# A fused adaLN, attention and mixture-of-experts kernel: loads on one queue, one mask product per bank, residual kept in PSUM, another top-2 chain, and a new split of the rotation work

### What does this kernel compute?

```python
mod = (silu(c) @ wmod).reshape(2, 6, 1, 128)           # c: 2 x 128, wmod: 128 x 768
sa, ca, ga, sb, cb, gb = (mod[:, i] for i in range(6))
ga = (2 * (ga >= 0) - 1) * maximum(abs(ga), 0.25)      # gb likewise
h = layernorm(x) * (1 + ca) + sa                       # x: 2 x 1024 x 128
q = rope(h @ Wq) * 64 ** -0.5                          # 16 heads of 64
k, v = split(h @ Wkv)                                  # one key and value head for all
k = rope(k)
x = x + ga * (softmax(causal(q @ k.T)) @ v @ Wo)
h = layernorm(x) * (1 + cb) + sb
probs = softmax(h @ gate_w.T)                          # 8 experts
w, sel = top_k(probs, 2)
x = x + gb * sum_e(comb[e] * (h @ expert_w[e].T + expert_b[e]))   # comb: w at sel, else 0
```

### Which lines change?

Loads: the packed first load is cut into c, the first part of wmod and wkv; all but the tiny c now go on SyncE's queue, in the order xo, wm0, x0, wq0, rope_q, wkv, rope_k0, wq1, and so on. The identity matrix is no longer loaded but made by GpSimd (iota) and VectorE (compare). GpSimd rotates queries (0,1), (1,0) and (1,1) instead of the last two. Six splits of probabilities on GpSimd become five and three unsplit (fp32) products become two. One mask product per PSUM bank covers all the quads in it. Each of the last block's output copies goes in two halves. The residual stays in PSUM through the second norm, VectorE does `h2T/1`, the gates take a shorter chain, and the router's exp runs on all eight logits beside the search for the two largest. All orders are new.

```diff
-UNSPLIT = {(0, 0), (1, 0), (2, 0)}
-SPLIT_BY_POOL = {(1, 1), (3, 3), (4, 0), (5, 0), (7, 1), (7, 3)}
+UNSPLIT = {(0, 0), (1, 1)}
+SPLIT_BY_POOL = {(2, 2), (4, 2), (6, 3), (7, 1), (7, 4)}
 KEYS_BY_POOL = {1}
-QUERIES_BY_POOL = {(1, 0), (1, 1)}
+QUERIES_BY_POOL = {(0, 1), (1, 0), (1, 1)}
...
-        warm/0/10@3 mod/0@2 warm/1/3@3 xT/2@2 warm/2/2@3 q/0/0@1 warm/3/1@3 q/1/1@3 q/0/1@0 xT/0@2 q/1/0@3
-        warm/4/2@2 kv/0@3 qT/0/0@2 qT/0/1@0 warm/5/2@1 kT/0@1 warm/6/2@2 xT/1@2 qT/1/0@3 scores/0/0@1 kv/1@2
...
+        warm/0/10@3 mod/0@3 warm/1/3@2 xT/2@1 warm/2/6@2 q/1/0@3 q/0/0@1 q/0/1@2 xT/0@0 warm/3/3@3 kv/0@0 mod/1@2
+        qT/0/0@1 kT/0@3 xT/1@2 warm/4/2@1 qT/0/1@1 kv/1@2 scores/0/0@0 warm/5/1@3 gates@2 scores/0/1@1 qT/1/0@3
...
     "pool": """
-        rstd/2 rstd/0 rstd/1 qrope/1/0 qrope/1/1 krope/1 norm/0/0 norm/0/1 norm/1/0 norm/2/0 norm/2/1 psplit/1/1
-        norm/3/0 vlow/1 norm/3/1 consts norm/4/0 norm/4/1 norm/4/2 scale/0 norm/4/3 psplit/3/3 psplit/4/0 norm/5/0
-        norm/5/1 norm/5/2 norm/5/3 norm/6/0 norm/6/1 psplit/5/0 norm/6/2 rstd2/0 norm/6/3 norm/7/0 norm/7/1 norm/7/2
-        norm/7/3 scale/1 psplit/7/1 psplit/7/3 rstd2/1""",
+        consts rstd/2 rstd/0 rstd/1 qrope/0/1 qrope/1/0 krope/1 norm/0/0 norm/0/1 qrope/1/1 norm/1/0 norm/2/0
+        norm/2/1 scale/0 norm/3/0 norm/3/1 norm/4/0 psplit/2/2 vlow/1 norm/4/1 norm/4/2 norm/4/3 norm/5/0 norm/5/1
+        norm/5/2 norm/5/3 psplit/4/2 norm/6/0 norm/6/1 norm/6/2 norm/6/3 norm/7/0 norm/7/1 rstd2/0 norm/7/2 norm/7/3
+        psplit/6/3 scale/1 psplit/7/1 psplit/7/4 rstd2/1""",
...
-    ("sp", "xo"), ("act", "first"), ("sp", "x0"), ("act", "wq0"), ("sp", "rope_k0"), ("act", "rope_q"), ("sp",
-    "wq1"), ("sp", "small"), ("sp", "x1"), ("sp", "rope_k1"), ("sp", "mod1"), ("sp", "wo"), ("sp", "we"), ("sp",
-    "eb")]
+    ("act", "c"), ("sp", "xo"), ("sp", "wm0"), ("sp", "x0"), ("sp", "wq0"), ("sp", "rope_q"), ("sp", "wkv"), ("sp",
+    "rope_k0"), ("sp", "wq1"), ("sp", "small"), ("sp", "x1"), ("sp", "rope_k1"), ("sp", "mod1"), ("sp", "wo"),
+    ("sp", "we"), ("sp", "eb")]
...
+        def o_columns(stage):
+            half = COLS // 2
+            return slice(stage[2] * half, (stage[2] + 1) * half) if len(stage) > 2 else slice(0, COLS)
...
-                    parts.append((base + j * T, base + (j + 1) * T, mask_pick[:].rearrange("p h t -> p (h t)"), mask_rows[:]))
...
+                pick, width = mask_pick[:].rearrange("p h t -> p (h t)"), (j + 1) * T
+                if width > BANK:
+                    last = nc.tensor.matmul(to[:, j * T:width], pick, mask_rows[:], start=False, stop=True)
+                else:
+                    in_bank = score_jobs(j)[m][2]
+                    for bank in sorted(set(banks)):
+                        columns = to[:, bank * BANK:bank * BANK + in_bank * width].rearrange("p (n c) -> p n c", c=width)[:, :, j * T:width]
+                        last = nc.tensor.matmul(columns, pick, mask_rows[:].unsqueeze(1).to_broadcast([T, in_bank, T]), start=False, stop=True)
...
+                if name == "ident":
+                    dve.wait_ge(diagonal_ready, 1)
+                    nc.vector.tensor_scalar(ident_sb[:], diagonal[:], 0.0, None, ALU.is_equal).then_inc(ident_ready, 1)
...
-                    nc.vector.tensor_tensor(x_own[:, u, :], x_own[:, u, :], from_[:, 0:DIM], ALU.add).then_inc(free_of(stage), 1)
-                    wait_taken(dve, stage)
-                    link(nc.vector.bn_stats(stats2[:], x_own[:, u, :]))
+                    link(nc.vector.tensor_tensor(from_[:, 0:DIM], from_[:, 0:DIM], x_own[:, u, :], ALU.add))
+                    link(nc.vector.bn_stats(stats2[:], from_[:, 0:DIM]))
                     link(nc.vector.bn_aggr(mean_var2[:], stats2[:]))
                     nc.vector.tensor_scalar_add(var_eps2[:], mean_var2[:, 1:2], EPS).then_inc(stats2_ready, 1)
+                    nc.vector.tensor_copy(x_own[:, u, :], from_[:, 0:DIM])
...
+                elif name == "h2T":
+                    u = stage[1]
+                    from_ = wait_full(dve, ("norm2T", u))
+                    nc.vector.tensor_scalar(h2T[:, u], from_[:, 0:T], mod_cols[:, CB:CB + 1], mod_cols[:, SB:SB + 1], ALU.mult, ALU.add)\
+                        .then_inc(free_of(("norm2T", u)), 1)
                 elif name == "top":
                     u = stage[1]
-                    logits = wait_full(dve, ("router", u))[:, 0:EXPERTS]
-                    link(nc.vector.max(sorted_l[:], logits))
-                    nc.vector.tensor_reduce(neg_top[:], sorted_l[:, 0:1], AX.X, ALU.max, negate=True).then_inc(sorted_ready, 1)
-                    nc.vector.max_index(top_idx[:], sorted_l[:], logits).then_inc(free_of(("router", u)), 1)
+                    from_ = wait_full(dve, ("router", u))[:, 0:EXPERTS]
+                    nc.vector.tensor_reduce(neg_top[:], from_, AX.X, ALU.max, negate=True)
+                    nc.vector.tensor_copy(logits[:], from_).then_inc(free_of(("router", u)), 1)
                     wait_taken(dve, ("router", u))
+                    link(nc.vector.max(sorted_l[:], logits[:]))
+                    link(nc.vector.max_index(top_idx[:], sorted_l[:], logits[:]))
                     link(nc.vector.tensor_reduce(top_idx_f[:], top_idx[:].unsqueeze(2), AX.X, ALU.max))
...
+                    link(nc.vector.tensor_scalar(chosen[:, 0], iota_sb[:, :, 0:3], top_idx_f[:, 0:1], None, ALU.is_equal))
+                    link(nc.vector.scalar_tensor_tensor(out=chosen[:, 1], in0=iota_sb[:, :, 0:3], scalar=top_idx_f[:, 1:2], in1=chosen[:, 0],
+                                                        op0=ALU.is_equal, op1=ALU.add))
                 elif name == "weights":
...
                     link(nc.vector.reciprocal(e_rec[:], e_sum[:]))
-                    link(nc.vector.tensor_scalar(top_w[:], e_sorted[:, 0:TOPK], e_rec[:], None, ALU.mult))
-                    for k in range(TOPK):
-                        last = nc.vector.tensor_scalar(comb_k[:, k, :].rearrange("p (x y) -> p x y", x=3), iota_sb[:, :, 0:3],
-                                                       top_idx_f[:, k:k + 1], top_w[:, k:k + 1], ALU.is_equal, ALU.mult)
-                    link(last)
-                    nc.vector.tensor_reduce(comb[:, u], comb_k[:, :, 0:EXPERTS].rearrange("p k e -> p e k"), AX.X, ALU.add)\
-                        .then_inc(comb_ready, 1)
+                    nc.vector.scalar_tensor_tensor(out=comb[:, u], in0=chosen[:, 1].rearrange("p x y -> p (x y)")[:, 0:EXPERTS], scalar=e_rec[:],
+                                                   in1=e_all[:], op0=ALU.mult, op1=ALU.mult).then_inc(comb_ready, 1)
...
+            nc.gpsimd.iota(diagonal[:], pattern=[[1, T]], base=0, channel_multiplier=-1,
+                           allow_small_or_imprecise_dtypes=True).then_inc(diagonal_ready, 1)
```

More of the change, by code:

```diff
@@ L61 @@
[L61 to L65, removed]
@@ new lines @@
+        qT/0/0@1 kT/0@3 xT/1@2 warm/4/2@1 qT/0/1@1 kv/1@2 scores/0/0@0 warm/5/1@3 gates@2 scores/0/1@1 qT/1/0@3
+        scores/1/0@0 q/1/1@2 scores/2/0@1 turn/0/0@2 kT/1@3 scores/2/1@0 scores/3/0@1 qT/1/1@2 pv/0/0 scores/3/1@0
+        turn/1/0@3 turn/1/1@2 scores/4/0@1 turn/2/0@2 pv/1/0 turn/2/1@3 scores/4/1@0 pv/1/1 scores/4/2@1 turn/2/2@2
+        pv/2/0 scores/4/3@0 pv/2/1 scores/5/0@1 turn/3/0@3 turn/3/1@2 scores/5/1@0 pv/2/2 turn/3/2@3 scores/5/2@1
+        pv/3/0 turn/3/3@2 pv/3/1 scores/5/3@0 pv/3/2 scores/6/0@1 turn/4/0@2 pv/3/3 turn/4/1@3 scores/6/1@0
@@ new lines @@
+        turn/4/2@2 pv/4/0 pv/4/1 scores/6/2@1 turn/4/3@3 turn/4/4@2 scores/6/3@0 pv/4/2 turn/5/0@3 turn/5/1@2
+        scores/7/0@1 pv/4/3 pv/4/4 turn/5/2@3 scores/7/1@0 turn/5/3@2 pv/5/0 scores/7/2@1 wo/0@3 scores/7/3@0
+        turn/5/4@2 turn/5/5@1 pv/5/1 pv/5/2 pv/5/3 turn/6/0@2 pv/5/4 turn/6/1@1 pv/5/5 turn/6/2@0 turn/6/3@2
+        turn/6/4@3 pv/6/0 norm2T/0@1 pv/6/1 turn/6/5@2 pv/6/2 turn/6/6@0 pv/6/3 pv/6/4 router/0@3 pv/6/5 turn/7/0@2
+        turn/7/1@1 turn/7/2@3 pv/6/6 turn/7/3@0 pv/7/0 turn/7/4@1 turn/7/5@3 pv/7/1 pv/7/2 turn/7/6@2 pv/7/3
@@ new lines @@
+        turn/7/7@1 pv/7/4 combT/0@3 pv/7/5 pv/7/6 pv/7/7 expert/0@1 bias/0@3 wo/1@2 warm/6/7@3 norm2T/1@1 warm/7/1@3
+        router/1@2 expert/1@0 combT/1@2 warm/8/1@3 bias/1@3""",
+    "act": """
+        silu normed/2 hT/2 normed/0 qraw/1/0 mask hT/0 qraw/0/1 normed/1 qhigh/0/0 khigh/0 hT/1 vhigh/0 qhigh/0/1
+        kvraw/1 vhigh/1 exp/0/0 gates exp/0/1 qhigh/1/0 qraw/1/1 exp/1/0 exp/2/0 split/0/0 khigh/1 exp/2/1 qhigh/1/1
+        exp/3/0 split/1/0 split/1/1 exp/3/1 split/2/0 exp/4/0 o/0 exp/4/1 split/2/1 o/1 exp/4/2 split/2/2 exp/4/3
+        split/3/0 split/3/1 exp/5/0 o/2 exp/5/1 split/3/2 split/3/3 exp/5/2 exp/5/3 split/4/0 split/4/1 o/3 exp/6/0
+        split/4/2 exp/6/1 split/4/3 split/4/4 exp/6/2 split/5/0 split/5/1 exp/6/3 split/5/2 exp/7/0 split/5/3
+        exp/7/1 exp/7/2 split/5/4 split/5/5 exp/7/3 split/6/0 o/4 split/6/1 split/6/2 split/6/3 o/5 split/6/4
```

(79 more changed lines are left out.)

86 lines of the change are left out of this document (27 added, 59 removed).

### What does the profiler show before the change?

One profiled execution on the slowest core, in us unless ns is written; L12 is line 12 of the kernel. 1 busy time (PEld: TensorE's weight loads), 2 busy tenths in 40 slices (PEclk: granted clock), 3 DMA queues, 4 the chain that ended last, 5 costly groups with the idle time before them and its releaser, 6 DMA issues.

```text
span 102.4 us, 1649 instructions; the slowest of 8 cores (101.1 to 102.4 us)
## 1 busy us (share of the span) xinstructions
PE 91.9 (90%) x504; PEld 70.0 (68%) x504; DVE 78.0 (76%) x199; ACT 66.7 (65%) x150; POOL 66.2 (65%) x60
## 2 busy tenths in 40 slices
PE   4998789599999999999999999999969999996950
PEld 3783238398975688588789988777849787493420
DVE  0415599996968948899799796979798989594591
ACT  1432599888599998987889379699948675200200
POOL 2020336998958499999699999999999571002000
PEclk9999999999999999999999999999999999999999
DMA  2999940000000000000000000000000000000000
GB/s 25 217 152 321 398 184 3 0 0 0 6 3 0 0 0 0 0 6 0 0 3 0 0 0 0 0 6 0 0 3 0 0 6 0 0 3 26 0 0 26
DMA packets 2185, 3.56 MB, mean 35 GB/s; under 512 B 248, under 2 KB 1152, under 8 KB 2176
## 3 DMA queue, kind: packets, MB, share of 16 engines
q1 hardware_dynamic: 1744, 2.83, 9.2%
q10 hardware_dynamic: 432, 0.62, 3.2%
HBM read 3.32 MB, written 0.13 MB: 34 GB/s over the span
## 4 chain that ended last, share of the span: by engine, by line
PE 43%; DVE 15%; ACT 14%; issue 14%; DMA 7%; POOL 3%; POOLq 1%; SPq 0%; ACTq 0%; DVEq 0%
PE X L397 16%; PE X L494 10%; DMA x_sb<-x_dram 7%; ACT P L563 4%; PE O L418 4%; PE O L423 4%; ACT P_high L631 2%; ACT q_parts L623 2%; PE X L503 2%; PE O L412 2%; DVE normed L825 2%; DVE stats L704 2%; ACT normed L582 2%; DVE max_neg L690 2%; ACT o_low L639 1%
## 5 line engine op out<-in xcount | busy, mean ns | idle before, releaser
L961 POOL TENSOR_TENSOR P<-P,recips 128x1024 f32<-128x1024 f32 (+4 forms) x23 | 34.5, 1525 | 1.5 <-DVE recips L797 1.5
L690 DVE TENSOR_REDUCE max_neg<-X 128x1 f32<-128x640 f32 (+7 forms) x23 | 22.6, 986 | 4.8 <-PE X L397 4.5
L563 ACT ACTIVATE P<-X,max_neg 128x128 f32<-128x128 f32 (+7 forms) x32 | 23.6, 743 | 3.6 <-DVE max_neg L690 3.2
L494 PE MATMUL X<-first_sb,P 128*128 128x128 f32 x144 | 20.6, 276 | 0.2 <-ACT P L563 0.2
L802 DVE TENSOR_TENSOR P_low<-X,P_high 128x512 fp32r<-128x512 f32 x27 | 18.1, 683 | 2.4 <-ACT P_high L631 2.2
L494 PEld LDWEIGHTS X<-first_sb,P 128*128 128x128 f32 x144 | 16.3, 141 | 3.2 <-DVE P_low L802 0.6
L631 ACT CAST P_high<-X 128x512 fp32r<-128x512 f32 x27 | 15.2, 588 | 5.1 <-PE X L494 4.1
L397 PE MATMUL X<-k_high,q_parts 128*128 128x512 f32 (+3 forms) x48 | 15.5, 378 | 0.5 <-ACT P L563 0.2
L431 PE MATMUL X<-ones_r 128*128 128x512 f32 x34 | 13.8, 523 | 2.2 <-POOL ones_r L977 1.3
L418 PE MATMUL O<-P_high,values 128*128 128x512 f32 x33 | 14.6, 443 | 0.0
L397 PE MATMUL X<-k_low,q_parts 128*128 128x512 f32 (+3 forms) x48 | 14.0, 345 | 0.0
(11 more groups left out here) (120 smaller groups left out, 140.1 us busy)
## 6 DMA issues: line engine op xcount, KB each, us to landing
x_sb<-x_dram SPq DMA_DIRECT2D x2, 256.0 KB, 7.8
wo_raw<-wo_dram SPq DMA_DIRECT2D x1, 512.0 KB, 8.6
we_raw<-expert_w_dram SPq DMA_DIRECT2D x1, 512.0 KB, 9.1
rope_k<-table_k_dram SPq DMA_DIRECT2D x2, 192.0 KB, 8.1
first_sb<-first_dram ACTq DMA_DIRECT2D x1, 256.5 KB, 3.2
wq_sb<-wq_dram ACTq DMA_DIRECT2D x1, 256.0 KB, 7.7
wq_sb<-wq_dram SPq DMA_DIRECT2D x1, 256.0 KB, 8.2
wmod_sb<-wmod_dram SPq DMA_DIRECT2D x1, 256.0 KB, 8.4
```

Of the source, the lines that this page charges most:

```text
L494: last = nc.tensor.transpose(to[:, quad * T:(quad + 1) * T], P[:, PLACE[j] % WHOLE, quad, kb * T:(kb + 1) * T], ident_sb)
L563: last = nc.scalar.activation(P[:, at, quad, 0:width], from_[:, base:base + width], ACT.Exp, bias=max_neg[:, at, quad:quad + 1], accum_out ...
L690: nc.vector.tensor_reduce(to, chunks, AX.X, ALU.max, negate=True).then_inc(max_ready, 1)
L961: nc.gpsimd.tensor_tensor(P[:, at, q0:q1, 0:width], P[:, at, q0:q1, 0:width], recips[:, at, q0:q1].unsqueeze(2).to_broadcast([T, q1 - q0, ...
```

### How long did it take before?

| what | value |
|---|---|
| measured time, median of 3 | 104.31 us (104.0 to 106.08) |
| the profiled execution's own time | 104.14 us |
| its span on the slowest core | 102.4 us (cores 101.1 to 102.4) |
| granted clock of TensorE | 0.995 to 1.0 on all cores |
| busy: PE, DVE, ACT, POOL | 91.9, 78.0, 66.7, 66.2 us |
| chain that ended last | PE 43%, DVE 15%, ACT 14%, issue 14%, DMA 7%, POOL 3% |
| loads | 3.32 MB read, on two queues (2.83 and 0.62 MB moved) |

### What did the forecast say?

The prediction saw a start of some 21 us until first scores, a long stretch with PE carrying most of the chain, and a serial tail: 104.3 - 2.0 - 0.5 - 0.5 = 101.3 us, range 99.3 to 103.4 us.

### Did it help?

Run time went up by 2.8%.

The changed kernel takes 107.47 us (median of 10, 106.59 to 112.11) against 104.39 us (median of 10): 1.028 times the kernel before, 95% interval 1.0239 to 1.0321. It is 3.1 us slower. The ratios in this document leave out runs in which the cores of one die had a lower clock and took longer, such as the one of 112.11 us.

What follows compares the result with a forecast made beforehand.

Steps and rivals of the forecast that it cites:

- The load comes earlier, so the chain moves ahead by 1.7 to 2.5 us, and 2.0 us reach the end: Start: x_sb's load through at about 5 us, VectorE free at about 7 us; statistics-to-scores chain earlier, 2.0 us counted.
- The added rotation costs GpSimd 3.8 us, and fewer splits even it out: GpSimd: three added operations of 1.28 us against two fewer splits of about 1.9 us before its last norm.
- PE saves 0.5 us net in the middle: Middle: fewer mask products and one fp32 product replaced save PE about 0.8 us; new orders spend some, 0.5 us counted.
- The tail loses 0.5 us: Tail, residual to out: shorter top-2 chain, turn on VectorE and halved output copy together take 0.5 us off.
- Top 2: Tail: the top-2 chain of 2.0 us gets 0.2 us shorter.
- the turn on VectorE: Tail: doing the turn on VectorE takes 0.15 us off.
- copying the last output in halves: Tail: the halved output copy takes 0.2 us off.
- The way to the other side: the queries of the second half come late from GpSimd, and a single queue is slower: 105 us: Start: late queries (3.8 us against VectorE's 2.1) push scores and norms behind rotations, single queue delays the start; 105 us.

### Why was the prediction wrong?

**The main cause.** The change was forecast to take 3 us off and added 3.1 us, from 104.39 to 107.47. The loss is two things in the first 25 us that feed each other, and the second of them once more at the end. First, two operations of VectorE on 128x4 and 128x2 elements took 1.09 and 1.25 us instead of 0.16 us, each ending with the GpSimd rotation beside it. They are on the path: VectorE's list runs on with the first queries, and PE's next transpose waits for the buffer that the second one frees. In the kernel before, the first was over at 15.57 us, before GpSimd's first rotation at 16.35 us, and the gates came at 28 us; the change starts the rotations at 14.59 us and puts the gates between them. Second, PE, waiting for VectorE, was busy for 1.33 us of the 3 us from 15 us on (2.90 us in the same stretch before), and its granted clock fell from 1.0 to 0.5, from 2.4 to 1.2 GHz, on every core. With GpSimd's first rotation held until the one operation is done, and an operand of the other moved to PSUM, the kernel took 104.91 us; with the clock held by extra constant products alone, 105.45 us (and the second stall was gone on five of the eight cores); with both, 103.36 us. So the two account for 4.1 us (3.8 us by the ratios to the kernel before), more than the whole loss. The two stalls were not removed one by one.

The Trainium skill, "SBUF — State Buffer", section "Who interferes with whom", says that a VectorE instruction with two SBUF inputs contends with a GpSimd instruction that reads SBUF, and that the ports they share are an exclusive lock. The traces agree: 1.25 us with two SBUF inputs, 0.16 us with one of the two in PSUM, each beside a rotation of 1.3 us.

**The load comes earlier, so the chain moves ahead by 1.7 to 2.5 us, and 2.0 us reach the end.** This is the step that failed. The load did come earlier on the new queue: the first key group's statistics started at 6.0 to 7.9 us on the eight cores, against 7.1 to 8.7 us, 1.1 us earlier in the median and 2.65 us on the slowest cores. It was forecast to be in at about 5 us and to wait for VectorE until 7 us; it was the other way round, VectorE stood idle for 0.65 to 1.5 us until it came. But in lists that are worked in order an early load helps only as far as the next wait for a later one. PE's product of the second half of the queries stands ahead of the turn of the normalised rows, waits for its weights until 10.84 us, and lets the turn start at 11.77. VectorE's statistics of the second key group stand ahead of the first queries and wait until 12.04 us, 3.25 us idle. When those two waits and the first stall were over, keys and queries had 0.4 us left of the 2.65 us on the slowest cores (rotation of the first keys at 16.40 us, 16.77 before) and nothing in the median of the eight (16.25 and 16.12 us), and then came the second stall. With the stalls out and the clock held, the gain at the first turned probabilities of the slowest core is 0.6 us (27.81 against 28.41), not 2.0, and it did not come through the first scores, which are at 20.6 to 21.9 us against 20.0 to 21.3: the second key group's keys reach GpSimd 0.8 us earlier (23.54 against 24.36 us), as their product now stands ahead of the first scores. Moving the statistics alone brought 0.7 us in all (106.76 us), since the second key group, whose product also stands ahead of the first scores, then came later.

**The added rotation costs GpSimd 3.8 us, and fewer splits even it out.** The sizes held: the three operations took 1.26 to 1.27 us each, and from the first turned probabilities to the second tile's residual the time is 63.55 us against 63.59, as it would be if the two even out. GpSimd's first rotation started 1.8 us earlier (14.59 against 16.35 us), not 3. What was missing is what GpSimd does to VectorE while it rotates. The cost was looked for in GpSimd's own queue, and fell on its neighbour.

**PE saves 0.5 us net in the middle.** That stretch is shorter by 0.04 us (63.59 to 63.55), though the mask products took 6.4 us of PE's busy time instead of 7.5 and the unsplit ones 2.1 instead of 3.1. Why the end of the stretch did not move was not tried by itself. VectorE has stalls of the same kind in it, which no run took out by itself: with the residual in PSUM, the first tile's normalising takes 0.39 us beside GpSimd's `norm`, where it took 1.38 us from SBUF, and the new last step of top 2, with two inputs in SBUF, takes 0.65 us beside a GpSimd cast and 0.23 us alone. What either is worth in the time stays open.

**The tail loses 0.5 us.** By the forecast the tail gets 0.5 us shorter. Top 2 got shorter by 0.13 us (2.03 to 1.90) and the turn on VectorE 0.14 us (0.61 to 0.47 from its start to the router's), near the 0.2 and 0.15 us forecast, but copying the last output in halves was put at 0.2 us and is worth nothing (4.82 us from the first expert product to the residual either way). Where the clock held, the tail from the second tile's residual to the last sum is 7.95 us instead of 8.11, a gain of 0.16 us. On three cores, the slowest among them, the clock fell there too, the second tile's expert products took 3.3 to 3.5 us instead of 1.96, and the tail took 8.8 to 9.0 us.

**The way to the other side: the queries of the second half come late from GpSimd, and a single queue is slower: 105 us.** The kernel did come out on this side, at 107.47 us, but by neither mechanism. Those queries were ready at 18.43 us, and PE turned them at 22.22, so it was not they that were late. VectorE took up the second key group's load at 11.3 to 12.3 us, against 11.4 to 12.7 us before, and the loads ended in the sixth slice of either profile page (141 and 184 GB/s, 3 GB/s in the seventh): no run shows the single queue to be slower. The forecast had no term for the clock, which stood at 1.0 throughout the kernel before, with constant products laid into its gaps. A new order moves the gaps.

### What carries over to other kernels?

When work goes to GpSimd, list the VectorE operations that will run beside it and have both operands in SBUF: even one on 128x2 elements waits for the whole GpSimd operation (1.25 us here for 0.16 us of work), and putting one operand in PSUM or letting it go first takes that away. Operations that read one wide tensor from SBUF belong on the list too: the normalising of 128x128 elements took 1.38 us beside GpSimd and 0.35 us alone. An earlier load is worth what the next wait in each in-order list leaves of it. Constant products that hold TensorE's clock belong to one schedule: after every reordering, look at the granted clock by slices and at the idle gaps of PE again.

### What did the runs show of the hardware?

- The fall of the clock spreads the cores of one program. With the same instructions it had fallen by 18 us on core 0 (0.69 in the stretch from 15 us) and not on core 3 (1.00 there, 0.84 in the next), with spans of 105.3 and 103.1 us. The spans of the eight cores lie 2.2 us apart, against 1.3 us in the kernel before and 1.3 us with the stalls out and the clock held. The time is that of the slowest core, so it holds the worst case of eight.
- A VectorE operation that began within 0.02 us of GpSimd's rotation took 0.16 us on five cores of a run and 1.3 us on the other three, with the same instructions.
- Extra work on PE made the kernel faster: 22 more constant products, 2.0 us less (107.47 to 105.45).
- The Trainium skill, "TensorE: Matmul & The Clock Gate", section "What's actually happening", says that the clock has two levels, set by how busy the engine has recently been. The traces agree: 1.0 and 0.5, with means between them where a stretch holds both; four transposes of 128x128 took 0.60 us at 1.0 and 1.09 us at 0.5.
